# Decoder layer on one core: the last three head pairs walked by token halves, with the sixth pair's weights loaded twice

**Profiler page.** How to read it: one execution, slowest core, us unless ns; L and a number is a source line. 1 busy time by engine, 2 the same in 40 slices (tenths; PEclk the granted TensorE clock), 3 DMA queues, 4 the chain that set the end, 5 groups by cost and what they waited for, 6 DMA issues and landing times.

```text
span 355.8 us, 7922 instructions
## 1 busy us (share of the span) xinstructions
PE 329.1 (92%) x2798; PEld 283.0 (80%) x2798; DVE 245.9 (69%) x499; ACT 246.9 (69%) x627; POOL 186.8 (52%) x174
## 2 busy tenths in 40 slices
PE   0888999999999999999999999999788699998896
PEld 0676978998889988889988899888677477776885
DVE  4999876756658566576664767656948959857744
ACT  1567798897797887889779887787725466636440
POOL 5856973765475476367547675553680853222100
PEclk9999999999999999999999999999969879999899
DMA  6780020011012012000201202710000000000002
GB/s 219 183 207 3 30 90 2 30 41 48 0 29 88 0 29 88 0 24 26 68 0 31 89 2 46 88 19 1 2 0 2 2 1 2 2 2 1 2 30 88
DMA packets 22055, 14.38 MB, mean 40 GB/s; under 512 B 10632, under 2 KB 22032, under 8 KB 22032
## 3 DMA queue, kind: packets, MB, share of 16 engines
q1 hardware_dynamic: 22032, 14.08, 15.1%
HBM read 11.98 MB, written 1.05 MB: 37 GB/s over the span
## 4 chain that ended last, share of the span: by engine, by line
PE 74%; DVE 15%; ACT 5%; issue 3%; POOL 1%; DMA 1%; SPq 0%; ACTq 0%; DVEq 0%; POOLq 0%
PE banks L838 20%; PE banks L898 13%; PE banks L884 10%; PE banks L869 7%; PE banks L850 4%; PE banks L859 3%; PE banks L1033 3%; PE banks L1110 2%; PE banks L1076 2%; PE banks L1049 2%; DVE xn L1193 2%; PE banks L1017 2%; DVE sin_t L1255 2%; DVE fhm_lo L1463 2%; PE banks L1000 1%
## 5 line engine op out<-in xcount | busy, mean ns | idle before, releaser
L491 POOL TENSOR_TENSOR qk<-cos_t,sin_t 128x512 f32<-128x512 f32 x64 | 82.6, 1290 | 83.1 <-DVE sin_t L1255 83.1
L1253 DVE TENSOR_TENSOR cos_t<-banks,cst 128x512 f32<-128x512 f32 x64 | 43.9, 686 | 35.9 <-ACT swapped L653 35.8
L660 ACT ACTIVATE expd<-masked,nmax 128x64 f32<-128x64 f32 x128 | 43.1, 337 | 11.5 <-DVE nmax L1265 11.1
L652 ACT ACTIVATE swapped<-banks 64x512 f32<-64x512 f32 x64 | 38.1, 595 | 15.7 <-PE banks L838 14.8
L1255 DVE TENSOR_TENSOR sin_t<-swapped,cst 128x512 f32<-128x512 f32 x64 | 47.5, 742 | 0.0
L1283 DVE TENSOR_TENSOR ao_lo<-banks,ao_hi 128x512 fp32r<-128x512 f32 x32 | 22.0, 687 | 26.1 <-ACT ao_hi L682 26.1
L838 PE MATMUL banks<-xT_hi,wqk_hi 128*128 128x512 f32 x112 | 38.2, 423 | 1.0 <-ACT xT_hi L630 0.7
L653 ACT ACTIVATE swapped<-banks 64x512 f32<-64x512 f32 x64 | 37.8, 591 | 0.7
L869 PE MATMUL banks<-probsT,vals 128*128 128x128 f32 x256 | 34.2, 276 | 2.2 <-ACT probsT L670 2.2
L838 PE MATMUL banks<-xT_lo,wqk_hi 128*128 128x512 f32 x112 | 35.5, 399 | 0.0
L838 PE MATMUL banks<-xT_hi,wqk_lo 128*128 128x512 f32 x112 | 35.2, 396 | 0.0
(11 more groups left out here) (174 smaller groups left out, 791.5 us busy)
## 6 DMA issues: line engine op xcount, KB each, us to landing
w_st<-in_L_attn_w_qkv SPq DMA_DIRECT2D x24, 256.0 KB, 3.1
wo_st<-in_L_attn_w_out SPq DMA_DIRECT2D x8, 256.0 KB, 2.6
xr<-in_x SPq DMA_DIRECT2D x4, 256.0 KB, 3.6
kblk<-kT SPq DMA_DIRECT2D x16, 64.0 KB, 3.1
out<-xn SPq DMA_DIRECT2D x8, 128.0 KB, 1.7
cx<-in_ctx SPq DMA_DIRECT2D x3, 256.0 KB, 6.7
xn<-in_L_ffn_A SPq DMA_DIRECT2D x1, 512.0 KB, 3.9
xn<-in_L_ffn_B SPq DMA_DIRECT2D x2, 256.0 KB, 5.0
```

What stands on the lines that cost most here:

```text
L491: pool.tensor_tensor(qk[h][i][:, :], cos_t[i][:, :], sin_t[i][:, :], ALU.add).then_inc(qk_roped[i], 1)
L652: act.activation(swapped[i][0:S, :], bk[S:P, :], ACT.Copy)
L660: i = act.activation(expd[h][:, t, :], masked[h][:, t, :], ACT.Exp, bias=nmax[h][:, t:t + 1], scale=1.0, accum_out=rsum[h][:, t:t + 1])
L1253: dve.tensor_tensor(cos_t[i][:, :].rearrange("p (b n) -> p b n", n=S), bk[:, :].rearrange("p (b n) -> p b n", n=S), cos.unsqueeze(1).to_br ...
```

**Starting point.**

| what | value |
|---|---|
| median of 3 runs | 353.45 us (353.22 to 357.82) |
| the profiled execution, its own time / its span | 357.68 us / 355.8 us |
| PE busy / PEld busy | 329.1 us (92%) / 283.0 us (80%) |
| DVE / ACT / POOL busy | 245.9 (69%) / 246.9 (69%) / 186.8 us (52%) |
| share of the chain that ended last: PE / DVE / ACT | 74% / 15% / 5% |
| PE busy from 80 to 250 us | all of it, at a granted clock of 1.00 |
| chain of waits: output projection (L898, x24) from 242.17 us | 2.83 us |
| chain of waits: output projection (L898, x24) from 260.71 us | 4.92 us |

**Computes.**

```python
x = x + self_attention(layernorm(x), w_qkv, w_out)     # 16 heads of 128, rope, causal softmax
x = x + cross_attention(layernorm(x), ctx, ctx, ...)   # 16 heads of 16, 4 kv heads, rms norm, rope, causal softmax
x = x + expert_ffn(layernorm(x), A, B, Wr, br)         # 8 experts of rank 64, the best one per token
```

**Modification.** The loop now ends after five pairs (0 to 4). The sixth, seventh and eighth (indices 5, 6, 7) run as 12 units written out: half 0 of the sixth, seventh and eighth, then half 1 of the eighth, seventh and sixth. The seventh keeps its own tiles for split weights; the eighth takes over those of the looped pairs, and the sixth is loaded and split a second time, as pair index 8. Preparation of the queries moves: the statistics and the weighing of token duos 0 and 1 are in units 9 and 10 of VectorE, GpSimd does duo 0 in unit 10 and duo 1 behind unit 11, and TensorE has the tail of the last units between the first transposes and scores of cross-attention.

```diff
-LOOPED = PAIRS - 2
-LAST = ((PAIRS - 2, 0), (PAIRS - 1, 0), (PAIRS - 2, 1), (PAIRS - 1, 1))
+LOOPED = PAIRS - 3
+SIX, SEVEN, EIGHT, SIXTH_AGAIN = range(LOOPED, LOOPED + 4)
+LAST = ((SIX, 0, True), (SEVEN, 0, True), (EIGHT, 0, True), (EIGHT, 1, False), (SEVEN, 1, False), (SIXTH_AGAIN, 1, True))
...
-            with sp.Fori(1, PAIRS) as i:
+            def reload(i, pair):
                 sp.wait_ge(wqk_hi_done, i * 2)
                 sp.wait_ge(wqk_lo_done, i * 2)
                 sp.wait_ge(wv_hi_done, i)
                 sp.wait_ge(wv_lo_done, i)
                 for w in range(3):
-                    load_w(i, w)
+                    load_w(pair, w)
                 sp.wait_ge(wo_hi_done, i)
                 sp.wait_ge(wo_lo_done, i)
-                load_wo(i)
+                load_wo(pair)
+            with sp.Fori(1, LOOPED) as i:
+                reload(i, i)
+            for i in (SIX, SEVEN, EIGHT):
+                reload(i, i)
+            reload(SIXTH_AGAIN, SIX)
...
# GpSimd
-            for j in range(8):
+            for j in range(12):
...
                 if j == 3:
-                    lo_o(PAIRS - 2)
+                    lo_o(SIX)
+                    lo_qk(0, EIGHT)
+                if j == 4:
+                    lo_qk(1, EIGHT)
+                    lo_v(EIGHT)
                 if j == 5:
-                    lo_o(PAIRS - 1)
+                    lo_o(SEVEN)
+                if j == 7:
+                    lo_o(EIGHT)
+                    lo_qk(0, SIXTH_AGAIN)
+                if j == 8:
+                    lo_qk(1, SIXTH_AGAIN)
+                    lo_v(SIXTH_AGAIN)
+                if j == 11:
+                    lo_o(SIXTH_AGAIN)
                 rope_add(n, j % 2)
                 normalise(n - 1, (j - 1) % 2)
-            queries(0)
+                if j == 10:
+                    queries(0)
+                    query_factor(0)
+            queries(1)
             normalise(ALL - 1, 1)
-            query_factor(0)
-            queries(1)
             query_factor(1)
...
# ScalarE
-            for j in range(8):
+            for j in range(12):
...
                 if j == 3:
-                    hi_o(PAIRS - 2)
+                    hi_o(SIX)
+                    hi_qk(0, EIGHT)
+                    hi_qk(1, EIGHT)
+                if j == 4:
+                    hi_v(EIGHT)
                 if j == 5:
-                    hi_o(PAIRS - 1)
+                    hi_o(SEVEN)
+                if j == 7:
+                    hi_o(EIGHT)
+                    hi_qk(0, SIXTH_AGAIN)
+                if j == 8:
+                    hi_qk(1, SIXTH_AGAIN)
+                    hi_v(SIXTH_AGAIN)
+                if j == 11:
+                    hi_o(SIXTH_AGAIN)
                 unit(LOOPED * 4 + j, 2 * LOOPED + j // 2, j % 4, "loop")
             copy_probsT(ALL - 2)
-            exponentials(ALL - 1, 1)
-            ao_high(ALL - 2, 1, 0)
             copy_qT(0)
+            exponentials(ALL - 1, 1)
+            ao_high(ALL - 2, 1, 0)
             copy_probsT(ALL - 1)
+            copy_qT(1)
             ao_high(ALL - 1, 1, 1)
...
# TensorE
-            scores(ALL - 1, 1)
-            transpose_probs(ALL - 2, 0)
-            attend(ALL - 2, SLOTS - 1, 1, 0)
             queries(0)
-            pe.wait_ge(v_copied, SLOTS)
-            project_out(SLOTS - 2, *LAST[2], 0)
-            transpose_probs(ALL - 1, 1)
+            scores(ALL - 1, 1)
+            transpose_probs(ALL - 2, 0)
             pe.wait_ge(cons_done, 1)
             pe.wait_ge(kblk_loaded, 16 * XH)
             cross_scores(0)
+            attend(ALL - 2, SLOTS - 1, 1, 0)
+            pe.wait_ge(v_copied, SLOTS)
+            project_out(SLOTS - 2, SEVEN, 0, False)
+            transpose_probs(ALL - 1, 1)
+            queries(1)
             attend(ALL - 1, SLOTS - 1, 1, 1)
             pe.wait_ge(mask_done, ALL)
             cross_scores(1)
             pe.wait_ge(out_added, SLOTS - 1)
-            project_out(SLOTS - 1, *LAST[3], 1)
+            project_out(SLOTS - 1, SIXTH_AGAIN, 1, True)
...
# VectorE
-                if j == 7:
-                    query_stats(0)
                 rope(n, 1)
-                if j == 7:
-                    query_weigh(0)
...
-            mask_and_max(ALL - 1, 1)
-            query_stats(1)
-            query_weigh(1)
-            reciprocals(ALL - 1, 1)
-            ao_low(ALL - 2, 1, 0)
-            add_out(SLOTS - 2, 1)
+                if j == 9:
+                    query_stats(0)
+                    query_weigh(0)
+                    query_stats(1)
+                if j == 10:
+                    query_weigh(1)
...
+            mask_and_max(ALL - 1, 1)
             for v in range(UNITS):
                 cross_max(v)
                 cross_shift(v)
                 if v == 0:
+                    reciprocals(ALL - 1, 1)
+                    ao_low(ALL - 2, 1, 0)
+                if v == 1:
+                    add_out(SLOTS - 2, 1)
                     ao_low(ALL - 1, 1, 1)
```

More of the change, by code:

```diff
@@ L353, in home, with late @@
         def home(it):
-            return 1 if isinstance(it, int) and it == PAIRS - 1 else 0
+            return 1 if isinstance(it, int) and it == SEVEN else 0
+        def late(it):
+            return isinstance(it, int) and it > SIX
         def prep_groups():
@@ L456, in lo_qk @@
                 pool.wait_ge(wqk_hi_done, it * 2 + h + 1)
-                if needed(it) and not home(it):
+                if needed(it) and not late(it):
                     pool.wait_ge(qk_done[1], it * 4 - 1 + h)
@@ L549, in _ @@
                 iteration(it, "loop")
-            for j in range(8):
+            for j in range(12):
                 n = LOOPED * 4 + j
                 if j == 0:
-                    lo_qk(1, PAIRS - 2)
-                    lo_v(PAIRS - 2)
+                    lo_qk(1, SIX)
+                    lo_v(SIX)
                 if j == 1:
-                    lo_qk(0, PAIRS - 1)
+                    lo_qk(0, SEVEN)
                 if j == 2:
-                    lo_qk(1, PAIRS - 1)
-                    lo_v(PAIRS - 1)
+                    lo_qk(1, SEVEN)
+                    lo_v(SEVEN)
                 if j == 3:
-                    lo_o(PAIRS - 2)
-                if j == 5:
-                    lo_o(PAIRS - 1)
+                    lo_o(SIX)
[3 more added lines that the diff above has]
+                    lo_v(EIGHT)
+                if j == 5:
+                    lo_o(SEVEN)
[7 more added lines that the diff above has]
+                    lo_o(SIXTH_AGAIN)
                 rope_add(n, j % 2)
                 normalise(n - 1, (j - 1) % 2)
-            queries(0)
+                if j == 10:
+                    queries(0)
+                    query_factor(0)
+            queries(1)
             normalise(ALL - 1, 1)
-            query_factor(0)
-            queries(1)
             query_factor(1)
@@ L607, in hi_qk @@
                 act.wait_ge(wqk_loaded, it * 32 + 32)
-                if needed(it) and not home(it):
+                if needed(it) and not late(it):
                     act.wait_ge(qk_done[1], it * 4 - 1 + h)
                     act.wait_ge(wqk_lo_done, it * 2 - 1 + h)
+                if late(it) and not home(it):
+                    act.wait_ge(qk_done[1], (4 * SIX if it == EIGHT else 4 * SEVEN + 2) + 1 + h)
+                    act.wait_ge(wqk_lo_done, (2 * SIX if it == EIGHT else 2 * EIGHT) + 1 + h)
                 act.activation(wqk[home(it)][0][h][:, :, :, :], w_st[:, :, 0:2, h * HD:(h + 1) * HD], ACT.Copy).then_inc(wqk_hi_done, 1)
@@ L614, in hi_v @@
                 act.wait_ge(wv_loaded, it * 16 + 16)
-                if needed(it) and not home(it):
+                if needed(it) and not late(it):
                     act.wait_ge(v_done, it * 2)
                     act.wait_ge(wv_lo_done, it)
+                if late(it) and not home(it):
+                    act.wait_ge(v_done, 2 * SIX + (1 if it == EIGHT else 4))
+                    act.wait_ge(wv_lo_done, (SIX if it == EIGHT else EIGHT) + 1)
                 act.activation(wv[home(it)][0][:, :, :], w_st[:, :, 2, :], ACT.Copy).then_inc(wv_hi_done, 1)
@@ L621, in hi_o @@
                 act.wait_ge(wo_loaded, it * 16 + 16)
-                if needed(it) and not home(it):
+                if needed(it) and not late(it):
                     act.wait_ge(out_done, it * 2)
                     act.wait_ge(wo_lo_done, it)
+                if late(it) and not home(it):
+                    act.wait_ge(out_done, 2 * SIX + (1 if it == EIGHT else 4))
+                    act.wait_ge(wo_lo_done, (SIX if it == EIGHT else EIGHT) + 1)
                 act.activation(wo[home(it)][0][:, :, :], wo_st[:, :, :], ACT.Copy).then_inc(wo_hi_done, 1)
@@ L712, in _ @@
                 iteration(it, "loop")
-            for j in range(8):
+            for j in range(12):
                 if j == 0:
-                    hi_qk(1, PAIRS - 2)
-                    hi_v(PAIRS - 2)
+                    hi_qk(1, SIX)
```

(75 more changed lines are left out.)

**Predicted.** TensorE was taken to set the pace while head pairs are in flight, and a serial hand-over between engines where attention gives way to cross-attention. 353.45 - 4.5 + 4.9 + 2.5 gave about 356.5 us, range 352.0 to 360.5.

**Effect.** Slower: a run takes 3.4% more time than it did.

With the change the kernel takes 366.83 us (median of five executions, 364.40 to 367.80) against 353.45 us before: a ratio of 1.0337, 95% interval 1.0287 to 1.0386. The ratios compare fast executions only and need not be the quotient of the two medians, which is 1.0379 here (two slow executions of the third experiment's kernel, and two of the kernel before in the fifth, count in medians alone). By its ratio the change costs 3.37% of 353.45 us, which is 11.9 us; the medians lie 13.4 us apart. The median of before rests here on five executions (353.07 to 357.82 us); on the two later occasions, with 16 and 17 executions, it was 355.34 and 355.27 us. The execution that was profiled after the change took 364.40 us, its span is 362.3 us.

The account below looks back on a forecast made before the run.

Parts of the forecast that it names:

- a wait of 4.9 us of TensorE: After TensorE's value projection: a new wait of 4.9 us for the transposed probabilities, because the eighth pair's weights load late.
- 2.5 us of slower matmuls: Behind the new 4.9 us wait: a lower clock was to slow TensorE's matmuls, adding 2.5 us.
- the 3.1 us assumed: On the loading queue: landing time of the eighth pair's query and key weights after issue, put at 3.1 us.
- The forecast's other side: Clock does not fall after the new wait, and the hand-over gives back all idle time and its slow stretch: about 352 us.
- the gain at the hand-over: From attention to cross-attention: most of 3.9 us idle time goes and, with the slow stretch, about 4.5 us returns.
- the one weight split more on GpSimd: In the last unit: GpSimd gets one more weight split, a reason why not all 3.9 us idle time goes; no separate size.
- a slow stretch: At the hand-over: a 24-matmul output projection took 4.92 us against 2.83 us at full clock, counted within the 4.5 us returned.
- The extra load and splits: Apart from the late eighth-pair load: the added loads and splits were to lie in slack, with no time put on them.

Follow-up runs that it names:

- the third experiment's kernel: Changed kernel with the eighth pair's weight loads ahead of the seventh's output weights and the hand-over as before the change: 355.94 us, ratio 0.9974.
- the fifth: Changed kernel with eighth pair's loads earlier, GpSimd's output-weight split and query factor behind the last rotation, first queries in unit 9: 355.15 us, ratio 0.9997.

**Why the prediction was wrong.**

The kernel was forecast at 356.5 us, between 352.0 and 360.5, and took 366.83 us. The direction was right, but 3.05 us were forecast; the loss is 13.4 us by the medians and 11.9 us by the ratio (1.0337). The sums below go by the ratios, in per cent of 353.45 us, since each later kernel was compared with the kernel before on its own chip. A difference of two such ratios is uncertain by 2 to 2.5 us either way, an estimate from their intervals.

**The main cause is the place of the eighth pair's weight load in the one loading queue, and it was foreseen.** The load of its query and key weights stands behind the seventh pair's output weights, and those wait until GpSimd has split the sixth's. The forecast gave this a wait of 4.9 us of TensorE and 2.5 us of slower matmuls; the trace has 5.30 us and 2.4 us. The landing took 3.9 us against the 3.1 us assumed. With the eighth pair's loads alone put ahead of the seventh's output weights, the kernel took 358.74 us, ratio 1.0107 to before instead of 1.0337: 8.1 us of the 11.9. The forecast's other side, that the clock would not fall after this wait, did not come: it was granted at 0.50 from 196 to 202 us.

**The step that failed is the gain at the hand-over.** The forecast said that the idle time of 3.9 us where attention gives way to cross-attention would mostly go, since query preparation now runs inside units that TensorE fills, and that this "returns about 4.5 us"; it named the one weight split more on GpSimd as a small deduction. In the trace the hand-over became 2.6 us longer, and putting it back as before on all engines, with the bad queue order kept, brought 366.83 down to 362.96 us, a ratio of 1.0233 instead of 1.0337, or 3.7 us. A loss of 3.7 us where a gain of 4.5 was put is an error of 8.2 us, out of 8.9 us by which the forecast missed the loss of 11.9. What was not added up is GpSimd's own queue: 4.8 us of queries, 0.7 us of query factor and 1.3 us of weight split stand in program order ahead of the last rotation, half of which VectorE had ready 3.0 us before GpSimd began it and the rest 1.1 us before. The last scores waited 3.50 us against 1.16 us before, and TensorE fell to half clock again (0.50 from 264 to 274 us). TensorE was full while the queries were prepared, but GpSimd, which prepared them, came too late to what TensorE needed next. With the split, the factor and the queries moved off that place, TensorE's order unchanged and the queue order corrected, the last scores waited 0.18 us and the kernel took 355.15 us, ratio 0.9997.

The gain of 4.5 us also held 2.1 us of a slow stretch (4.92 - 2.83). It was read from an execution of 357.68 us and taken off a median of 353.45; no trace shows whether an execution near the median has that stretch.

**The extra load and splits were rightly put in slack.** With both the queue order corrected and the hand-over as before, the kernel took 355.94 us, ratio 0.9974 (0.9925 to 1.0023).

**What stays open.** By the ratios the two causes make 8.1 + 3.7 = 11.8 us of 11.9. The traces locate 7.5 us of the early hole and 2.6 us of the hand-over, 10.1 us together. The rest is in no trace: the changed kernel's profiled execution is its fastest, 364.40 us at a mean clock of 0.972, while the other four have 0.967 and 366.54 to 367.80 us, and that of before is 4.2 us slower than its median. A further stretch at half clock in those four would agree with this, but no trace shows it. The kernel with queue order and GpSimd's queue both corrected is in its trace 2.9 us ahead of before at the last output projection and 2.8 us ahead at the end (spans of 353.0 and 355.8 us), and yet the medians are equal (355.15 against 355.27 us). Its traced execution lies at its median (355.03 us), that of before does not, so these 2.9 us are no measure of a gain. How long the hand-over of before is in an execution near its median stays open.

**What to carry to other kernels.**

When a change lets one more load or split run ahead, follow each wait of the issuing queue in program order: a load whose own tile has long been free still waits behind the one in front, and a consumer that asks for it right behind the producer of that other wait makes a chain through every engine. Work that is moved "under" a full engine has to be summed on the engine that does it, in program order, up to the next thing the full engine needs from it. Here GpSimd's idle time of 5.4 us one unit earlier could take the queries, while the same work in the next unit made TensorE wait. Even so the moved preparation brought no gain: the ratio was 0.9997, against 0.9974 with the hand-over left as it was, and the intervals overlap. Give an idle gap of TensorE its price in clock too: here 5.3 us of waiting came with 2.4 us of slower matmuls. And take a term for a slow stretch from an execution that is as fast as the time it is taken off.

**What the runs showed of the hardware.**

The scatter of one and the same kernel goes with its mean granted clock. In 16 executions of the kernel before on one chip, those at a mean granted clock of 0.990 took 353.5 to 354.3 us, those at 0.976 took 357.4 to 357.9 us, and the one at 0.967 took 358.75 us. In the trace with the early hole the clock was granted at 0.50 or 1.00 (1.2 or 2.4 GHz) and values between only where a window holds a switch; it was still mostly at 1.00 from 194 to 196 us, with TensorE idle, at 0.50 from 196 on, and it rose again between 202 and 204, after TensorE had been busy again from 198. The Trainium skill, in "TensorE: Matmul & The Clock Gate", Part 1, describes the gate as one with these two levels, throttled by default and released by activity. The trace agrees with the two levels, with the fall after idle time and with the rise after work. It agrees with the default too, but by durations and not by the clock column, which says 1.00 from the start: a pair of 128x512 projection matmuls took 1.05 us in TensorE's first work (it begins at 8.4 us), as against 0.62 us a little later and 1.03 us at half clock in the early hole:

```profile
12.88 1.05 PE L883 MATMUL banks<-xT_hi,wqk_lo 128*128 128x512 f32 x2
...
15.10 0.62 PE L883 MATMUL banks<-xT_hi,wqk_lo 128*128 128x512 f32 x2
...
201.53 1.03 PE L883 MATMUL banks<-xT_hi,wqk_lo 128*128 128x512 f32 x2
```

So the mean granted clock leaves this first slow stretch out.

VectorE and GpSimd slow each other down. VectorE's weighing of two query tiles (L1377, two operands in SBUF) took 0.87 us at 286.55, where GpSimd was idle, and 2.18 us at 255.89, where GpSimd prepared queries; with GpSimd's queries moved one unit earlier, its next two rotation adds took 2.97 us beside a VectorE that was busy throughout, against 2.48 us in the changed kernel, where VectorE was mostly idle. The Trainium skill says in "GPSIMD Engine Reference", section 1, that GpSimd's SBUF interfaces are shared with VectorE and that they contend with VectorE instructions that have two SBUF inputs; these rows agree with it. Query preparation that runs on both engines at once was thus dearer here than its parts.
